# Two-branch transformer layer on one core: routing of the mixture of experts with maxima, one scan and bf16 masks, and the second norm's weight and bias moved to ScalarE

### Which function is being tuned?

```python
xt = layer_norm(hidden, ln2_w, ln2_b).reshape(T, D)      # T = 4096, D = 256
logits = xt @ router_w                                   # 16 experts
probs = softmax(logits)
m1 = one_hot(argmax(probs)); m2 = one_hot(argmax(logits without the first))
loc1 = cumsum(m1, 0) - 1
loc2 = cumsum(m2, 0) - 1 + m1.sum(0)
m1 = m1 * (loc1 < C); m2 = m2 * (loc2 < C)               # C = 512 slots an expert
g1, g2 = (probs * m1).sum(-1), (probs * m2).sum(-1)      # then divided by their sum
xin = tokens of each expert's slots                      # 16 x 512 x 256
h = gelu(xin @ fc1_w + fc1_b)                            # 1024 wide
eout = (h @ fc2_w + fc2_b) * 0.8
moe_out = g1, g2 weighted sum of eout, back at the tokens
```

### What does the change do?

- Stage C leaves out VectorE's multiplication by ln2_w and addition of ln2_b. The stored rows are the plain norm; ScalarE applies weight and bias per partition as it evicts the transposed chunk (C) and the transposed expert rows (E). In E it evicts each half twice, once as the rounded high part and once whole in float32.
- Stage D: logits and all cubes are laid out by expert, then tile. Each choice is a maximum, a comparison, a multiplication by a falling rank and another maximum, in place of 32 top-8 and 32 index operations. Places come from one scan over the 512 values of a mask and from products of bf16 masks with bf16 matrices. Second place's probability is the exponential of the gap. Slots of both choices are worked out together.
- All eight chunks of the first branch's attention have a place of their own. Units 6 to 9 stand between the steps that collect; units 10 to 15 come last, and VectorE adds the base to them.
- VectorE, not POOL, splits the first expert's first weights. Both first gathers are issued in D. The wait for the stores of the base moves from D's end to the first scatter.
- The factor 0.8 moves from E (bias on POOL, result on VectorE) into the gates.

```diff
@@ stage C
-                settle(last)
-                settle(dve.tensor_tensor(now, now, const["ln2w"][:, :].unsqueeze(1).to_broadcast([P, TPC, D]), ALU.mult))
-                dve.tensor_tensor(now, now, const["ln2b"][:, :].unsqueeze(1).to_broadcast([P, TPC, D]),
-                                  ALU.add).then_inc(xt_ready, 1)
+                last.then_inc(xt_ready, 1)
...
                     if k < KD:
                         out = xtT[:, k, :]
+                        how = {"scale": const["ln2w"][:, k:k + 1], "bias": const["ln2b"][:, k:k + 1]}
...
-                    act.activation(out, src, ACT.Copy).then_inc(back_out, 1)
+                    act.activation(out, src, ACT.Identity, **how).then_inc(back_out, 1)
@@ stage D, TensorE
             def counts(n):
-                pe.wait_ge(masks_ready, n + 1)
-                m = mask[n][:, :, :].rearrange("p t e -> p (t e)")
-                pe.matmul(banks[:, COUNTS + 2 * n, :], const["upper"][:, :], m, start=True, stop=True)
-                pe.matmul(banks[:, COUNTS + 2 * n + 1, :], const["ones"][:, :], m, start=True, stop=True).then_inc(counted, 1)
+                pe.wait_ge(scanned, n + 1)
+                bank = banks[:, COUNTS + n, :]
+                pe.matmul(bank, const["onesb"][:, :], upto[n][:, :, :].rearrange("p e t -> p (e t)"), start=True, stop=False)
+                if n == 1:
+                    pe.matmul(bank.rearrange("p (e t) -> p e t", t=NTILE), const["onesb"][:, :],
+                              upto[0][:, :, NTILE - 1:NTILE].to_broadcast(cube), start=False, stop=False)
+                pe.matmul(bank, const["belowb"][:, :], mask[n][:, :, :].rearrange("p e t -> p (e t)"),
+                          start=False, stop=True).then_inc(counted, 1)
...
-            for n in range(6, UNITS):
+            for n in range(4, BEFORE):
                 unit(n)
-            for n in range(2):
-                collect(n)
+            for s in range(2 * STEPS):
+                collect(s)
+                if s % 2 == 0:
+                    unit(BEFORE + s // 2)
+            for n in range(EARLY, UNITS):
+                unit(n)
@@ stage D, POOL
-            for half in range(2):
-                cut = slice(half * F // 2, (half + 1) * F // 2)
-                pool.wait_ge(w1_high, half + 1)
-                pool.tensor_tensor(w1_parts[:, 1, :, cut], w1[:, :, cut], w1_parts[:, 0, :, cut].bitcast(F32),
-                                   ALU.subtract).then_inc(w1_split, 1)
...
             pool.wait_ge(rows_ready, 1)
-            gather_rows(pool, 0, xt_dram, xin, rows_of, rows_in)
+            for e in range(2):
+                gather_rows(pool, e, xt_dram, xin, rows_of, rows_in)
@@ stage D, VectorE
             def choose(n):
-                src = (probs, other)[n]
-                for t in range(NTILE):
-                    ins = dve.max(top8[:, t, :], src[:, t, :])
-                settle(ins)
-                for t in range(NTILE):
-                    ins = dve.max_index(top8_id[:, t, :], top8[:, t, :], src[:, t, :])
-                settle(ins)
-                settle(dve.tensor_copy(expert[n][:, :], top8_id[:, :, 0]))
-                dve.tensor_tensor(mask[n][:, :, :], experts.rearrange("p (t e) -> p t e", e=E), wide(expert[n][:, :]),
-                                  ALU.is_equal).then_inc(masks_ready, 1)
+                src = (exps, other)[n]
+                peaks = (top[:, 0, :], total[:, :])[n]
+                settle(dve.tensor_reduce(peaks, src[:, :, :].rearrange("p e t -> p t e"), AX.X, ALU.max))
+                if n == 1:
+                    dve.tensor_tensor(gap[:, :], total[:, :], peak[:, :], ALU.subtract).then_inc(gap_ready, 1)
+                settle(dve.tensor_tensor(work[:, :, :], src[:, :, :], wide(peaks), ALU.is_equal))
+                settle(dve.tensor_tensor(work[:, :, :], work[:, :, :], rank, ALU.mult))
+                settle(dve.tensor_reduce(best[:, n, :], work[:, :, :].rearrange("p e t -> p t e"), AX.X, ALU.max))
+                dve.tensor_tensor(mask[n][:, :, :], rank, wide(best[:, n, :]), ALU.is_equal).then_inc(masks_ready, 1)
                 dve.wait_ge(masks_ready, n + 1)
+                dve.tensor_tensor_scan(flat_of(upto[n][:, :, :]), flat_of(resets[:, :, :]), flat_of(mask[n][:, :, :]),
+                                       0.0, ALU.mult, ALU.add).then_inc(scanned, 1)
...
+            def find_places(n):
                 dve.wait_ge(counted, n + 1)
-                settle(dve.tensor_copy(total[:, :, :], banks[:, COUNTS + 2 * n + 1, :].rearrange("p (t e) -> p t e", e=E)))
-                for e in range(E):
-                    ins = dve.tensor_tensor_scan(upto[n][:, :, e], ones_cube[:, :], total[:, :, e], 0.0, ALU.mult, ALU.add)
...
+                settle(dve.tensor_tensor(work[:, :, :], banks[:, COUNTS + n, :].rearrange("p (e t) -> p e t", t=NTILE),
+                                         mask[n][:, :, :], ALU.mult))
+                settle(dve.tensor_reduce(place[:, n, :], work[:, :, :].rearrange("p e t -> p t e"), AX.X, ALU.add))
...
+            def add_base(n):
+                dve.wait_ge(unit_ready, n + 1)
+                dve.tensor_tensor(base[:, 2 * n:2 * n + 2, :], unit_bank(n).rearrange("p (j d) -> p j d", d=D),
+                                  base[:, 2 * n:2 * n + 2, :], ALU.add).then_inc(late_ready, 1)
+
+            for n in range(EARLY, UNITS):
+                add_base(n)
+                if n < EARLY + 2:
...
+                    dve.tensor_tensor(w1_parts[:, 1, :, cut], w1[:, :, cut], w1_parts[:, 0, :, cut].bitcast(F32),
+                                      ALU.subtract).then_inc(w1_split, 1)
@@ stage E
-            gather_rows(pool, 1, xt_dram, xin, rows_of, rows_in)
-            pool.wait_ge(b2_in, 16)
-            pool.tensor_scalar(b2[:, :, :], b2[:, :, :], KEEP, None, ALU.mult).then_inc(b2_scaled, 1)
...
-                    dve.tensor_tensor(xinT[:, LO, h, :], banks[:, XBANK + h, :], f32(xinT[:, HI, h, :]),
+                    dve.tensor_tensor(xinT[:, LO, h, :], x_whole[:, h, :], f32(xinT[:, HI, h, :]),
                                       ALU.subtract).then_inc(x_split, 1)
...
-                    act.activation(xinT[:, HI, h, :], banks[:, XBANK + h, :], ACT.Copy).then_inc(x_high, 1)
+                    how = {"scale": const["ln2w"][:, h:h + 1], "bias": const["ln2b"][:, h:h + 1]}
+                    act.activation(xinT[:, HI, h, :], banks[:, XBANK + h, :], ACT.Identity, **how)
+                    act.activation(x_whole[:, h, :], banks[:, XBANK + h, :], ACT.Identity, **how).then_inc(x_high, 1)
```

More of the change, by code:

```diff
@@ L204, in _ @@
                                pattern=[[1, P]], channel_multiplier=-1).then_inc(made, 1)
-            pool.affine_select(out=const["upper"][:, :], in_=const["upper"][:, :], compare_op=ALU.is_ge, fill=0.0, base=0,
-                               pattern=[[1, P]], channel_multiplier=-1).then_inc(made, 1)
+            pool.affine_select(out=const["belowb"][:, :], in_=const["belowb"][:, :], compare_op=ALU.is_ge, fill=0.0, base=-1,
+                               pattern=[[-1, P]], channel_multiplier=1).then_inc(made, 1)
         @block.vector
@@ L1028, in sem @@
             return ctx.enter_context(nc.semaphore(name))
-        cube = [P, NTILE, E]
+        cube = [P, E, NTILE]
         flat = [P, NTILE]
[L1032 to L1046, removed]
+        both = [P, 2, NTILE]
+        attT = sb("d_attT", [P, NCH, KD, CH])
+        exps, other, work = sb("d_exps", cube), sb("d_other", cube), sb("d_work", cube)
+        resets = sb("d_resets", cube)
+        mask = [sb(f"mask{n}", cube, BF16) for n in range(2)]
+        upto = [sb(f"upto{n}", cube, BF16) for n in range(2)]
+        peak, gap, denom, total = sb("d_peak", flat), sb("d_gap", flat), sb("denom", flat), sb("d_total", flat)
+        top, best, place = sb("d_top", both), sb("d_best", both), sb("d_place", both)
+        quarter, slot, cell, gates = sb("d_quarter", both), sb("d_slot", both), sb("d_cell", both), sb("d_gates", both)
+        in_cell = sb("in_cell", [P, 2, STEP, CELLS])
         in_slot = sb("in_slot", [P, RING, STEP, P])
-        in_cell = sb("in_cell", [P, 2, STEP, CELLS])
         values = sb("values", [P, RING, STEP, 2, CELLS])
@@ L1054, in stage_d @@
         step_done = sem("d_step_done")
+        ones_set = sem("d_ones_set")
+        resets_set = sem("resets_set")
         shifted = sem("d_shifted")
@@ L1057, in stage_d @@
         masks_ready = sem("masks_ready")
+        scanned = sem("scanned")
         counted = sem("counted")
+        gap_ready = sem("gap_ready")
+        second_ready = sem("second_ready")
         spread = sem("d_spread")
@@ L1061, in stage_d, with unit_bank @@
         rows_ready = sem("rows_ready")
-        att_in = [sem(f"att_in{i}") for i in range(PLACES)]
+        att_in = [sem(f"att_in{i}") for i in range(NCH)]
         unit_ready = sem("d_unit_ready")
-        base_ready = sem("base_ready")
-        base_stored = sem("base_stored")
```

(134 more changed lines are left out.)

83 lines of the change are left out of this document (32 added, 51 removed).

### What does the profiler show before the change?

How to read it: one execution, slowest core, us unless ns; L and a number is a source line. 1 busy time by engine, 2 the same in 40 slices (tenths; PEclk the granted TensorE clock), 3 DMA queues, 4 the chain that set the end, 5 groups by cost and what they waited for, 6 DMA issues and landing times. The chain is left out here.

```text
span 2385.4 us, 47376 instructions
## 1 busy us (share of the span) xinstructions
PE 2250.2 (94%) x18025; PEld 1344.2 (56%) x18025; DVE 1880.5 (79%) x3723; ACT 1512.0 (63%) x3190; POOL 493.9 (21%) x405
## 2 busy tenths in 40 slices
PE   7996999999999999999999999999996797999997
PEld 4553554545545545455455454544534676999997
DVE  5535899998998999989989999899814896666664
ACT  4541578787787787877877878778761212545443
POOL 0001000120120201201101001001004304777775
PEclk9996799999999999999999999999976798999999
DMA  7995405335254263352542533516015544445541
GB/s 231 293 236 185 55 10 74 46 47 64 34 68 56 30 74 45 49 64 31 72 54 31 74 44 50 64 29 74 3 20 165 157 156 116 111 110 123 126 118 31
DMA packets 145220, 203.78 MB, mean 85 GB/s; under 512 B 61226, under 2 KB 108032, under 8 KB 136704
## 3 DMA queue, kind: packets, MB, share of 16 engines
q1 hardware_dynamic: 132736, 191.11, 40.9%
q0 software_dynamic: 12288, 10.05, 3.5%
HBM read 134.24 MB, written 71.83 MB: 86 GB/s over the span
## 5 line engine op out<-in xcount | busy, mean ns | idle before, releaser
L738 DVE TENSOR_REDUCE rowmax<-m_banks 128x1 f32<-128x512 f32 (+3 forms) x2560 | 1377.5, 602 | 134.5 <-PE m_banks L665 82.5
L706 ACT ACTIVATE probs<-s_banks 128x512 f32<-128x512 f32 (+3 forms) x2560 | 1182.6, 540 | 329.9 <-PE s_banks L653 161.5
L653 PE MATMUL s_banks<-qs,ks 50*128 50x512 f32 (+3 forms) x2560 | 855.1, 435 | 8.2 <-ACT probs L706 5.0
L665 PE MATMUL m_banks<-ks,qs 48*128 48x512 f32 (+3 forms) x2560 | 829.7, 432 | 22.8 <-PEq L88 15.3
L653 PEld LDWEIGHTS s_banks<-qs,ks 50*128 50x128 f32 x2560 | 411.4, 187 | 390.5 <-ACT probs L706 371.2
L686 PE MATMUL v_bank<-probs,vs 128*32 128x512 f32 (+3 forms) x5120 | 611.4, 550 | 0.3
L665 PEld LDWEIGHTS m_banks<-ks,qs 48*128 48x128 f32 x2560 | 422.4, 189 | 229.4 <-DVE rowmax L738 183.4
L599 POOL CAST nparts<-negmax 128x16 fp32r<-128x16 f32 x64 | 12.6, 197 | 1174.6 <-DVE negmax L744 1174.6
L1485 PE MATMUL e_banks<-w_parts,hid_parts 128*128 128x256 f32 x1536 | 192.3, 287 | 1.7 <-DVE hid_parts L1404 1.4
L625 PE MATMUL m_banks<-c_identb,c_later_row 64*128 64x64 bf16 x1024 | 192.7, 198 | 0.0
L625 PE MATMUL m_banks<-c_identb,c_later_row_swapped 64*128 64x64 bf16 x1024 | 192.3, 197 | 0.0
(11 more groups left out here) (186 smaller groups left out, 1868.3 us busy)
## 6 DMA issues: line engine op xcount, KB each, us to landing
w<-in_L_ffn_fc_w SPq DMA_DIRECT2D x32, 1024.0 KB, 5.6
qs<-q_scratch SPq DMA_DIRECT2D x96, 256.0 KB, 8.4
ks<-k_scratch SPq DMA_DIRECT2D x96, 256.0 KB, 10.1
q_scratch<-parts SPq DMA_DIRECT2D x64, 256.0 KB, 4.4
k_scratch<-parts SPq DMA_DIRECT2D x64, 256.0 KB, 4.4
v_scratch<-vt SPq DMA_DIRECT2D x16, 512.0 KB, 7.7
v_in<-v_scratch SPq DMA_DIRECT2D x32, 256.0 KB, 11.1
qs<-mrows SPq DMA_DIRECT2D x512, 2.0 KB
```

Of the source, the lines that this page charges most:

```text
L653: ins = pe.matmul(bank, ks[rows, slot, h // 2, k * P:(k + 1) * P], qs[rows, slot, h // 2, q * CH + first:(q + 1) * CH], start=True, stop=n ...
L665: ins = pe.matmul(bank[:, 0:width], qs[rows, slot, h // 2, t * P:(t + 1) * P], ks[rows, slot, h // 2, c * CH:c * CH + width], start=True, ...
L706: act.activation(probs[:, n % PR, 0:width], s_banks[:, (NS * group + n) % SRING, 0:width], ACT.Exp, scale=SCALE).then_inc(p_ready, 1)
L738: dve.tensor_reduce(out, scores, AX.X, ALU.max).then_inc(m_used, 1)
```

### What were the times without the change?

| | |
|---|---|
| median of 3 runs | 2376.5 us (2374.47 to 2389.92) |
| profiled execution | 2387.14 us, span 2385.4 us |
| TensorE busy | 2250.2 us, 94% |
| VectorE busy | 1880.5 us, 79% |
| ScalarE busy | 1512.0 us, 63% |
| POOL busy | 493.9 us, 21% |
| granted TensorE clock, mean | 0.956 |

### Faster or slower?

| | before | after |
|---|---|---|
| median | 2375.66 us (2374.47 to 2389.92, 4 runs) | 2350.39 us (2343.74 to 2353.41, 4 runs) |
| profiled execution | 2387.14 us, span 2385.4 us | 2348.9 us, span 2347.2 us |
| VectorE busy | 1880.5 us | 1827.8 us |
| ScalarE busy | 1512.0 us | 1538.2 us |
| POOL busy | 493.9 us | 466.5 us |

The account below looks back on a forecast made before the run. VectorE, loads and TensorE in turn were to pace the second norm, VectorE alone the routing, TensorE the experts. Savings of 11 + 30 + 2 = 43 us gave 2333 us, range 2320 to 2347.

Parts of the forecast that it names:

- the end of the routing stage: Before the expert stage: closing units and second gather, about 1 us, charged against the first expert's gain.
- the routing chain: Routing stage, up to the first one-hot operation: VectorE's new chain takes 21 us in place of 50.8, so 30 go.
- Second norm: Second norm's stage: weight and bias passes of 9.8 and 14.0 us go, a little under half showing, 11 us.
- First expert: Start of the experts: POOL's bias scaling goes, about 4 us; two evictions cost 1.2, stage's end about 1; net 2.
- the eight one-hot steps stay as they are: Routing stage, after the new chain: the eight one-hot steps stay unchanged, with no gain or cost counted.

### Why was the prediction wrong?

The forecast was 2333 us, 43 us less than before, in a range of 2320 to 2347. The kernel took 2350.39 us, about 28 us less than before by the ratio (0.9882, 0.9856 to 0.9908). The direction was right and the time lay above the range, mainly because the end of the routing stage, charged 1 us, cost 12.4.

**Main cause of the gain: the routing chain, as forecast.** The forecast gave VectorE's new chain 21 us in place of 50.8. It became 22.8, in four traces of the new routing 22.0 to 22.9, against 50.8 in two traces of the old: 28.0 us gone. Of 18 passes over 512 values, all priced alike at 0.72 us, the eight reductions, which read across the new layout, were under-priced: 1.01 to 1.06 us each, where one over adjacent values had taken 0.68. That is some 2.8 us in all, more than the 2 that are missing. The page "SBUF — State Buffer" of the Trainium skill, section "Door 1: The DMA port swizzle (why `[64,N]` ≈ `[32,N]`)", says in a note that an access which goes to a new 16-byte line each time pays for it. This trace agrees, with 1.02 against 0.68 us at a stride of 128 bytes.

**Second norm: the mechanism held, the exact size was luck.** Of 23.8 us of VectorE passes a little under half was to show, 11 us, since loads and TensorE would end the waits instead. The stage went from 97.1 to 86.2 us, 10.9 less, but 17.3 less against a second trace of the kernel before, where it took 103.5. What went is TensorE's wait for VectorE's rows ahead of the transposes, 14.7 us before (19.5 in the second trace) and 3.4 after; its wait for loads hardly moved, 9.8 and 8.6. The waits of this stage, before and after (us in total, times, longest):

```profile
PE c_banks L997 <- DVE xt_now L935: 14.7, 4, 9.1
...
PE c_banks L999 <- DVE xt_now L935: 3.4, 2, 3.0
```

**First expert: right in size.** The forecast gave 4 us for POOL's scaling of the bias and took 1.2 for two more evictions, 2.8 in all. From the first expert's transposes to the end it went from 395.6 to 390.8 us, 4.8 less (3.0 less against the second trace of the kernel before). The evictions put off the first product by 1.3 us (3.4 after the transposes began, then 4.8). Without POOL's 10.6 us operation VectorE's subtraction takes 0.69 us each, and the second layer's 96 products run in 11.8 us, where they had taken 16.3. TensorE was busy for nearly all of those 16.3 us, but after its wait of 1.4 us for a subtraction the granted clock fell, to a mean of 0.79 in place of 1.00, a way that the forecast had not named. No run put the scaling back alone. The page "SBUF — State Buffer" of the Trainium skill, section "SBUF: two separate sides", states that a VectorE operation with two SBUF inputs and a POOL operation that reads SBUF exclude each other for a whole instruction. The trace agrees in the main: one subtraction took 9.4 us beside that operation, though it ended 1.2 us before the recorded end of POOL's. In the second expert the four evictions ended at 1978.3 and TensorE came to that expert's products at 1986.5, and from there to the end the time is the same, 360.7 us against 360.9, so nothing was paid again.

**The step that failed: the end of the routing stage.** The forecast charged about 1 us for "closing units and second gather before the stage ends" and said that "the eight one-hot steps stay as they are". Together the one-hot steps and the way from the row list to the first expert's transposes went from 36.6 to 49.0 us, 12.4 us given back. In parts:

- The second gather, 7.4 us. Its cost was put with that of the closing units, the last six projections, into the 1 us, with no term for its landing. But the stage could not be left before it had landed, and behind the first gather it landed 8.4 us after its last issue. With the second gather issued in the expert stage again, the stretch from the row list to the first transposes took 11.6 us in place of 19.0 and the whole span 7.1 us less. With the closing units left out and both gathers kept, it took 18.7.
- The last collecting step, 3.0 us. The one-hot operations did stay as they were, but TensorE's order around them did not: a unit of the projection was put ahead of the last step that collects, on the path to the row list. With that unit moved behind the step the stretch took 27.0 us, as before, in place of 30.1. TensorE's first collecting step took 2.05 us in that run in place of 3.68, so the run alone does not part the two; by the lines of the kernel after the unit put the step off by about 2.5 us, an estimate, and the rest is left for the slow first step.
- 2.0 us remain, 11.6 against 9.6. With one gather in the stage, VectorE's last addition of the base ended at 1948.2, and the first gather's last DMA, by its longest time to landing (6.0 us), at 1947.9. The stage ended at 1949.0, 1.1 us after that landing, where it ended 0.4 to 0.7 us after the last landing in the five other traces. That speaks for the addition, but it was not tried.

The sum by stretches is 10.9 + 28.0 + 4.8 - 12.4 = 31.3 us, within the measured interval of 22 to 34; against the second trace of the kernel before it is 35.7, and the medians differ by 25.3. Had the end of the stage cost the 1 us of the forecast, the sum would have been 43. The median lay 17.4 us above the forecast: 11.4 of that are the end of the stage, and without them it would have been about 2339 us, inside the range (an estimate). The other 6 us fall on no step that a trace shows: the stretches were read against an execution of the kernel before that was 11.5 us above its median, and there is no trace of a short one.

The range was too narrow in another way. It was centred on a gain read stage by stage, but the last stretch of the attention, which the change does not touch, ended anywhere between 1786.5 and 1805.3 us in six traces. A single profiled execution of 2387 us, read against a median of 2376, had shown that such a spread was there.

### What carries over to other kernels?

Moving a gather that POOL issues ahead of a point that all engines leave together made that point wait for its landing here; price it by issue to landing behind whatever is already queued, not by the time to issue it. Stores that SyncE issued did not hold the same point: with one gather in the stage, the last store landed 2.4 us after the stage had been left. An operation put "in a gap" of an in-order engine is free only if nothing behind it in that engine's order is on the path: look at what stands after it, the last time round above all. When a chain is shortened, write down each stretch up to the next common point, and check the stretches that the change is said to leave alone.

### What did the runs show of the hardware?

The granted TensorE clock at the end of the attention differed between executions of the same code there. The stretch from 1735 us to that end, in the kernel before (columns: stretch, length, busy time of PE, PEld, DVE, ACT, POOL with their instructions, granted clock, DMA share, GB/s):

```profile
1735.00:1805.30 70.30, 68.53 (x409) 27.10 (x401) 3.63 (x8) 44.05 (x102) 5.39 (x6) 0.66 0.11 17
```

and in the kernel after with the projection ahead of the last collecting step moved behind it:

```profile
1735.00:1786.50 51.50, 48.98 (x385) 20.59 (x385) 1.92 (x5) 42.20 (x99) 4.96 (x3) 1.00 0.15 23
```

A mean of 0.66 lies between the levels of 1.2 and 2.4 GHz. TensorE was busy nearly throughout in both. The two executions were not quite at the same place at 1735 us; counted from VectorE's last operation of the attention (1738.2 and 1736.4) to its end, the same work took 67.1 us and 50.1, 17.0 more at the lower clock. The mean was 0.76 in the second trace of the kernel before, in the kernel after and in that with the second gather moved (the attention ended at 1798.4 to 1799.0), and 0.94 with the last six projections left out (1792.8). What sets it was not tried.

A ScalarE eviction of 128x512 with a scale and a bias per partition took 0.77 us where the plain copy had taken 0.60. From the groups by line of the kernel after, and below of the kernel before:

```profile
L963 ACT ACTIVATE xtT<-c_banks,c_ln2b,c_ln2w 128x512 f32<-128x512 f32 x16 | 11.8, 774 | 29.2 <-PE c_banks L999 29.1
```

```profile
L961 ACT ACTIVATE xtT<-c_banks 128x512 f32<-128x512 f32 x16 | 9.0, 595 | 44.1 <-PE c_banks L997 44.1
```

Four gathers of 128 rows of 1 KB landed 3.9 to 4.6 us after their issue in the kernel before, as the only ones of the routing stage. The second four of eight in a row took 6.3 to 8.4 us in the kernel after, and 7.3 to 8.1 with the last six projections left out, when TensorE and VectorE had nothing to do. Being second is not the only way to be slow: in the kernel before, the four issued at the start of the expert stage, beside loads of biases and weights, took 7.6 to 9.8 us.

In all six traces the routing stage ended after the last gather issued in it had landed, by 0.4 to 0.7 us in five of them. With one gather in it, it ended 2.4 us before SyncE's last store had landed.
